# Attention and gated FFN block on eight cores: inverse denominators laid out by VectorE, layer-norm and gate steps moved, x loads moved behind weights and spread

**Profile.** How to read it: one execution, slowest core, us unless ns; L and a number is a source line. 1 busy time by engine, 2 the same in 40 slices (tenths; PEclk the granted TensorE clock), 3 DMA queues, 4 the chain that set the end, 5 groups by cost and what they waited for, 6 DMA issues and landing times.

```text
span 609.5 us, 23012 instructions; the slowest of 8 cores (605.3 to 609.5 us)
## 1 busy us (share of the span) xinstructions
PE 536.2 (88%) x9220; PEld 244.3 (40%) x9220; DVE 323.2 (53%) x641; ACT 321.2 (53%) x460; POOL 75.7 (12%) x166
## 2 busy tenths in 40 slices
PE   1785769999979799899998999899999998999992
PEld 1342234444434344344443444444444443444341
DVE  7445367895655543233444224455656555565477
ACT  3112123233646455677775777565756664665740
POOL 3101001111111111111312211001010100001014
PEclk9998789999999999999998999999999999999998
DMA  8999423244022111100735701222232346212003
GB/s 202 169 205 186 98 54 72 54 78 99 9 47 48 37 36 26 31 24 20 104 75 64 110 24 37 76 76 90 84 105 85 98 126 188 86 42 59 22 3 139
DMA packets 37579, 48.58 MB, mean 80 GB/s; under 512 B 19154, under 2 KB 25170, under 8 KB 37220
## 3 DMA queue, kind: packets, MB, share of 16 engines
q1 hardware_dynamic: 32544, 34.88, 21.6%
q0 software_dynamic: 4032, 11.03, 12.0%
q10 hardware_dynamic: 900, 1.21, 0.7%
HBM read 40.03 MB, written 8.39 MB: 79 GB/s over the span
## 4 chain that ended last, share of the span: by engine, by line
PE 68%; DVE 9%; issue 8%; DMA 7%; ACT 5%; SPq 1%; DVEq 1%; ACTq 0%; POOLq 0%
PE psF L491 41%; PE psS L582 11%; PE psO L608 8%; ACT P L765 4%; PE psS L588 4%; PE psO L639 4%; DMA wv<-w_v 3%; DMA tgT<-tg 2%; DVE rot L858 2%; DMA KT<-x 1%; DVE QO L954 1%; PE psO L627 1%; DVE rot L863 1%; PE psF L492 1%; DVE stats L820 1%
## 5 line engine op out<-in xcount | busy, mean ns | idle before, releaser
L765 ACT ACTIVATE P<-psS 128x1024 bf16<-128x1024 f32 (+1 forms) x320 | 270.0, 894 | 114.2 <-PE psS L582 61.2
L491 PE MATMUL psF<-xnT,wqk 128*32 128x512 bf16 x1536 | 131.3, 397 | 3.0 <-ACT xnT L687 1.4
L582 PE MATMUL psS<-QO,KT 64*128 64x512 bf16 (+3 forms) x640 | 104.1, 351 | 32.5 <-ACT P L765 32.0
L492 PE MATMUL psF<-xnT,wqk 128*32 128x512 bf16 x512 | 130.6, 398 | 0.0
L1086 POOL TENSOR_SCALAR_AFFINE_SELECT P<-P 128x256 bf16<-128x256 bf16 x128 | 52.9, 425 | 495.4 <-ACT P L765 495.3
L608 PE MATMUL psO<-P,VA 128*32 128x512 bf16 (+3 forms) x1272 | 87.5, 350 | 7.2 <-DVE oc L938 6.8
L491 PEld LDWEIGHTS psF<-xnT,wqk 128*32 128x32 bf16 x1536 | 49.6, 99 | 69.1 <-issue 33.2
L491 PE MATMUL psF<-wv,xnT 128*32 128x512 bf16 x768 | 62.5, 383 | 3.2 <-DMA wv<-w_v 2.1
L491 PE MATMUL psF<-wqk,xnT 128*32 128x512 bf16 x768 | 64.5, 380 | 0.6 <-DVE wv L887 0.6
L582 PEld LDWEIGHTS psS<-QO,KT 64*128 64x128 bf16 x640 | 28.7, 93 | 89.5 <-issue 84.0
L492 PE MATMUL psF<-wqk,xnT 128*32 128x512 bf16 x256 | 64.1, 381 | 0.0
(11 more groups left out here) (111 smaller groups left out, 617.0 us busy)
## 6 DMA issues: line engine op xcount, KB each, us to landing
wv<-x SPq DMA_DIRECT2D x12, 512.0 KB, 4.2
y<-wv SPq DMA_DIRECT2D x24, 256.0 KB, 2.6
QO<-x SPq DMA_DIRECT2D x8, 512.0 KB, 5.3
KT<-x SPq DMA_DIRECT2D x8, 512.0 KB, 6.0
wqk<-w_qk POOLq DMA_DIRECT2D x8, 512.0 KB, 24.5
oc<-dn SPq DMA_DIRECT2D x92, 32.0 KB, 1.9
oc<-dn SPq DMA_DIRECT2D x46, 64.0 KB, 2.0
wv<-w_v POOLq DMA_DIRECT2D x2, 1024.0 KB, 27.3
```

The lines of the kernel that those rows point to most:

```text
L491: tensor.matmul(out[lo:lo + 32, :], weights[:, lo:lo + 32], moving, start=start, stop=stop)
L492: return tensor.matmul(out[96:128, :], weights[:, 96:128], moving, start=start, stop=stop)
L582: mm = tensor.matmul(psS[:, lo + pre:lo + 512], KT[rows, kt:kt + 128], QO[rows, q + pre:q + 512], start=True, stop=not decay)
L765: scalar.activation(dst[:, :, pre:512], src[:, :, pre:512], AF.Exp, bias=-M0, scale=0.125).then_inc(a_exp, 1)
```

**Old kernel.**

| what | us |
|---|---|
| three timed runs, median (lowest to highest) | 613.38 (610.83 to 613.76) |
| the profiled execution, its own time | 611.15 |
| its span (first to last instruction), slowest core (6) | 609.5 |
| spans of the eight cores | 605.3 to 609.5 |
| busy in the span: PE / DVE / ACT / POOL | 536.2 / 323.2 / 321.2 / 75.7 |
| mean granted TensorE clock of core 6 | 0.979 |

**Reference program.**

```python
xn = (x - mean) / sqrt(var + 1e-5)                       # layer norm without weights
q, k, v = split(xn @ w_qkv)                              # 16 heads of 64
q, k = rotary(q), rotary(k)                              # for the heads with head % 4 >= 2
scores = q @ k.T / 8 + causal - e_h * |i - j| / exp(log_xi)   # decay for odd heads
s = (softmax(scores) @ v) @ w_o
gate = softmax(xn @ gate_w.T)                            # 8 experts
ffn = xn @ weight.T + (1/16) * lora(gate, xn, U, V)      # rank 16 for each expert
y = x + s * silu(ffn)
```

**Change tried.**

- `NORM_AT` puts the statistics of tiles 4 to 7 at steps 4, 5, 6, 7 instead of 1, 3, 5, 7, and those of tiles 8 to 11 two steps earlier; `NORM_LATER = 3`: the inverse deviation, `normalize_x` and the transposing DMA follow three steps after the statistics instead of one (the DMA was in the statistics' step in SP's program, waiting there).
- Gate units are finished 4 steps after their first step instead of 3, and on DVE before the evictions of the step.
- The six DMAs for each of the 23 pairs m = 8 to 30 are replaced by DVE copies at t = 3: four of 32 x 256 f32; ACT's second exponential writes both halves of the free dimension (512 columns), and where DVE made the reciprocal, a DVE copy 128 x 2 x 256 does it. The denominators' rows are `64*k + 32*h`. `normalize` of these pairs is at t = 5 for all (before 4, 7, 9 or 8); `log_den` waits for `a_rec` instead of `v_norm`.
- The loads of x tiles 4 to 7 wait for `d_wqk[5]` instead of `d_wv[0]`.
- The loads of x tiles 12 to 15 into `part_buf` are issued at the gate units 5, 7, 9 and 10.

```diff
-NORM_AT = {1: 4, 3: 5, 5: 6, 7: 7, 14: 8, 18: 9, 22: 10, 26: 11, 36: 12, 44: 13, 52: 14, 60: 15}
+NORM_AT = {4: 4, 5: 5, 6: 6, 7: 7, 12: 8, 16: 9, 20: 10, 24: 11, 36: 12, 44: 13, 52: 14, 60: 15}
+NORM_LATER = 3
+PART_AT = {5: 12, 7: 13, 9: 14, 10: 15}
@@ side_tables
-            finish[n] = first + 3
+            finish[n] = first + 4
@@
-def normalize_t(c, p):
-
-    if c == 0:
-        return 3
-    return (4 if p == 0 else 7, 9, 8)[c - 1]
+def normalize_t(m):
+
+    return 3 if direct_den(m) else 5
@@ denominators (PE)
-                        rows = slice(64 * h + 32 * k, 64 * h + 32 * k + 32)
+                        rows = slice(64 * k + 32 * h, 64 * k + 32 * h + 32)
@@ log_den (ACT)
-            if m >= 1:
-                scalar.wait_ge(v_norm, m)
             if direct_den(m):
+                if m >= 1:
+                    scalar.wait_ge(v_norm, m)
...
+                if m > NPAIR:
+                    scalar.wait_ge(a_rec, m)
@@ inverse_den (ACT)
+                scalar.wait_ge(v_norm, m)
+                scalar.activation(oc[:, 512:1024].rearrange("p (h q) -> p h q", h=2),
+                                  dn[:].rearrange("p (u q) -> p u q", u=1).broadcast_to([128, 2, 256]),
+                                  AF.Exp, bias=0.0, scale=-1.0).then_inc(a_rec, 1)
@@ DVE
+        def spread_inverse(m):
+
+            if reciprocal_on_dve(m):
+                vector.wait_ge(v_rec, 2 * (m - (8 * NC - 9)) + 2)
+                vector.wait_ge(v_norm, m)
+                vector.tensor_copy(oc[:, 512:1024].rearrange("p (h q) -> p h q", h=2),
+                                   dn[:].rearrange("p (u q) -> p u q", u=1).broadcast_to([128, 2, 256])
+                                   ).then_inc(v_both, 1)
+                vector.wait_ge(v_both, m - (8 * NC - 9) + 1)
+            else:
+                vector.wait_ge(a_rec, m + 1)
+            for k in range(2):
+                even, odd = slice(64 * k, 64 * k + 32), slice(64 * k + 32, 64 * k + 64)
+                vector.tensor_copy(oc[odd, 512:768], oc[even, 512:768])
+                last = vector.tensor_copy(oc[even, 768:1024], oc[odd, 768:1024])
+            last.then_inc(v_spread, 1)
@@ DVE, in step s
+            while gates < NT and FINISH_AT[UNIT_AT["g", gates, 0]] <= s:
+                finish("g", gates, 0)
+                gates += 1
             while handled < min(UNITS_BY[s], NUNIT - 2):
                 evict(handled, *todo[handled])
                 handled += 1
-            if s - 1 in NORM_AT:
-                normalize_x(NORM_AT[s - 1])
...
+            if s - NORM_LATER in NORM_AT:
+                normalize_x(NORM_AT[s - NORM_LATER])
@@ SP
-                if i == 9:
-                    sync.wait_ge(pe_fill, UNIT_AT["f", 7, 1] + 1)
-                    for j in range(12, NT):
-                        sync.dma_start(part_buf(j), x_t[j]).then_inc(d_part[j - 12], 16)
...
+                if i in PART_AT:
+                    j = PART_AT[i]
+                    sync.wait_ge(pe_fill, UNIT_AT["f", 3 if j < 14 else 7, 1] + 1)
+                    sync.dma_start(part_buf(j), x_t[j]).then_inc(d_part[j - 12], 16)
...
-        sync.wait_ge(d_wv[0], 16)
+        sync.wait_ge(d_wqk[5], 16)
...
-            if s in NORM_AT:
-                transpose_x(NORM_AT[s])
-            if t == inverse_t(c) + 1 and s > 3 and not direct_den(NPAIR * c + p - 1):
-                spread_inverse(NPAIR * c + p - 1)
+            if s - NORM_LATER in NORM_AT:
+                transpose_x(NORM_AT[s - NORM_LATER])
```

More of the change, by code:

```diff
@@ L279 @@
 INV_AT = (1, 2)
-SPREAD = ((0, 0, 0, 32), (0, 32, 0, 64), (0, 96, 32, 32), (1, 0, 64, 32), (1, 32, 64, 64), (1, 96, 96, 32))
+SPREAD_T = 3
 def inverse_t(c):
     return 2 if c else 1
-def normalize_t(c, p):
-    if c == 0:
-        return 3
-    return (4 if p == 0 else 7, 9, 8)[c - 1]
+def normalize_t(m):
+    return 3 if direct_den(m) else 5
 def diag_before(c, p, t):
@@ L431, in build @@
     d_part = [sem(f"d_part{k}") for k in range(4)]
-    d_den = sem("d_den")
+    v_spread = sem("v_spread")
+    v_both = sem("v_both")
     v_wm = sem("v_wm")
@@ L751, in inverse_den @@
             scalar.wait_ge(a_den, m + 1)
-            den = oc[:, 512:1024] if direct_den(m) else dn[:]
-            scalar.activation(den, den, AF.Exp, bias=0.0, scale=-1.0).then_inc(a_rec, 1)
+            if direct_den(m):
+                den = oc[:, 512:1024]
+                scalar.activation(den, den, AF.Exp, bias=0.0, scale=-1.0).then_inc(a_rec, 1)
+            else:
[3 more added lines that the diff above has]
+                                  AF.Exp, bias=0.0, scale=-1.0).then_inc(a_rec, 1)
         side = sigmoids()
@@ L770, in scalar_program @@
                 inverse_den(NPAIR * c + p - 1)
-            if s - 1 in NORM_AT:
-                inverse_deviation(NORM_AT[s - 1])
+            if s - NORM_LATER in NORM_AT:
+                inverse_deviation(NORM_AT[s - NORM_LATER])
             while gates < NT and FINISH_AT[UNIT_AT["g", gates, 0]] <= s:
@@ L939, in unload @@
             if reciprocal_on_dve(m):
+                if m == 8 * NC - 9:
+                    vector.wait_ge(a_rec, m)
+                else:
+                    vector.wait_ge(v_both, m - (8 * NC - 9))
                 vector.tensor_copy(dn[:], psO[:, 512:768]).then_inc(v_oc, 1)
@@ L952, in normalize @@
             else:
-                vector.wait_ge(d_den, 96 * (m - NPAIR + 1))
+                vector.wait_ge(v_spread, m - NPAIR + 1)
             vector.tensor_tensor(QO[:, lo:lo + 512], oc[:, 0:512], oc[:, 512:1024],
@@ L1013, in vector_program @@
                 handled += 1
-            if s - 1 in NORM_AT:
-                normalize_x(NORM_AT[s - 1])
-            while gates < NT and FINISH_AT[UNIT_AT["g", gates, 0]] <= s:
-                finish("g", gates, 0)
-                gates += 1
+            if s - NORM_LATER in NORM_AT:
+                normalize_x(NORM_AT[s - NORM_LATER])
             while finished < handled and (todo[finished][0] == "g"
@@ L1025, in vector_program @@
                 reciprocals(NPAIR * c + p - 1, INV_AT.index(t))
-            if t == normalize_t(c, p) and s > 3:
+            if t == SPREAD_T and s > 3 and not direct_den(NPAIR * c + p - 1):
+                spread_inverse(NPAIR * c + p - 1)
+            if s > 3 and t == normalize_t(NPAIR * c + p - 1):
                 normalize(NPAIR * c + p - 1)
@@ L1119, in transpose_x @@
                 load_x(i + 4)
[L1121 to L1129, removed]
         def load_res(j):
```

**Estimate beforehand.** PE bounds the kernel, with time to be had in chunk 0 and early chunk 1. Terms -10.9 - 8.9 + 1.5 + 0.5 + 1.8 - 1.6 = -17.6 us gave 593.5 profiled, 595.8 as median; range 584 to 608.

**Outcome.** Change in run time: -1.7%.

The changed kernel takes 602.37 us (median of 4 runs, 601.55 to 603.20), the kernel before 612.92 us beside it. The ratio is 0.983, 95% interval 0.980 to 0.986. So it is faster by 1.7%, 10.6 us, where 17.6 us were forecast. In some executions the cores of a die run at a lower granted clock and take several per cent longer; the medians and ratios here leave these out (with its one such run e1's median is the 595.6 us of which later expectations speak).

The account below looks back on a forecast made before the run.

Parts of the forecast that it names:

- The ring at tiles 4 to 7: Chunk 0: PE, ACT and DVE wait for each other; 22.6 us go, a 6.9 us x-data wait and 1.9 clock come.
- The wait for the transpose at q10: Iteration 12: PE waits for tile 7, normalized in step 10 behind a rotary eviction; new wait of 2.9 us.
- Tiles 8 to 11: Later in chunk 0: no term of their own; ACT was to meet the variance ready three steps later.
- Chunk 1: Chunk 1: two stalls go, 3.9 us, and waits behind `normalize` go, 2.6 and 2.4 us; sum -8.9 us.
- The copies: DVE, 23 pairs: four copies of 0.3 us each, 28 us in all, covered beside PE; 1.5 us on the path.
- Rival 3: DVE's program becomes the bound, copies delaying evictions in each of 23 pairs: slower, 617 us; chance 0.07.
- Gate 1: Steps 195 to 196: the copies of m = 23 stand before its finish; PE's 1.18 us `tgT` wait grows by 1.8.
- The other gates: DVE: the finish 4 steps on, ahead of evictions, stands almost where it stood; no cost except at gate 1.
- Part loads: Gate 10, near 511.60 us: spreading the four loads frees the queue and removes PE's 1.59 us wait; -1.6 us.
- Rival 2: Early stretch: waits for x replace most of the old ones, the clock falls twice, transposes queue; 608.6 us, chance 0.15.
- Rival 4: ACT stands at the same place for another reason, chunk 0's direct `log_den` awaiting `normalize`; 612 us, chance 0.05.
- The signs: If right: ACT's L692 waits nearly gone, PE busy over 0.85 in 36 to 97 us, one 7 us stall, among others.

Follow-up runs that it names:

- e1: The changed kernel with the statistics of x tiles 8 to 11 at steps 14, 18, 22, 26 as before the change: 595.18 us, ratio 0.970.
- e3: The changed kernel with the loads of x tiles 4 to 7 issued after w_v's first half again: 600.73 us, ratio 0.978.
- e9: e5 with the loads of x tiles 4 to 7 waiting for `d_wqk[5]` again: 588.77 us, ratio 0.964.
- e5: e1 with statistics of tiles 4 to 7 at steps 3 to 6 and their loads after w_v's first half: 586.97 us, ratio 0.958.
- e2: The changed kernel with the inverse denominators laid out by six DMAs per pair again, with old waits, normalize steps and rows: 605.46 us, ratio 0.987.
- e10: The kernel before the change with the inverse denominators' part alone (DVE copies, normalize at t = 5, new log_den waits): 615.70 us, ratio 1.008.
- e4: The changed kernel with gate units finished 3 steps after their first step and behind the evictions again: 603.62 us, ratio 0.983.
- e7: e1 with the four loads of x tiles 12 to 15 together at f 9 as before the change: 597.78 us, ratio 0.976.
- e6: e1 with gate unit 1 alone finished at step 195 instead of 196, ahead of the DVE copies: 590.71 us, ratio 0.965.

**Why the prediction was right or wrong.**

The direction and the range of 584 to 608 us held, and 602.4 lies just inside the forecast's 589 to 603. The size was 17.6 us against 10.6. The large miss has one name, the tiles 8 to 11; chunk 1 and the clock at `q10` are smaller ones.

- **The ring at tiles 4 to 7** (predicted -22.6 with the clock, +6.9 and +1.9 for a new wait): the size right, the reason of the new wait wrong. Steps 0 to 12 are 15.1 us shorter; forecast was 13.8. The new wait is 5.7 us in three pieces, not one of 6.9. I let DVE wait for x data until 63 us. Tile 6 landed at 59.9 (41.9 + 18.0), but DVE came to it only at 59.5 and waited 0.61 us. What holds PE is what stands on DVE ahead of the evictions: the statistics of tile 4, then those of tiles 5 and 6, then those of tile 7 with `normalize_x` of tile 4 and the pair's end. e3 and the cores without a wait for x show this, e9 that the data bind where DVE asks one step earlier. That the wrong reason gave nearly the right sum is luck.

```profile
60.10 0.69 DVE L829 BATCH_NORM_STATS2 stats<-KT 128x6 f32<-128x512 f32 x1 [0.61 <-DMA KT<-x]
```

- **The wait for the transpose at q10** (2.9 us): 3.79 us, its place and reason as said. Its clock fall was not in the sum; e5 takes most of the wait and the fall away and gives 4.9 us in steps 12 to 36.
- **Tiles 8 to 11**: the step that failed. The part on x tiles covered them with the words that ACT meets the variance ready, and priced DVE's side for tiles 4 to 7 alone. Their move to t = 0 cost 5.7 us of stalls more than before (8.22 against 2.53) and the clock beside them; e1 gives 8.4 us back in steps 12 to 36, and its median is 7.2 us below that of the changed kernel. With 7.2 us for this term the sum would have come to -10.4, beside 10.6 measured; that it meets so well is partly luck, as chunk 1 and `q10` were each 2 us off the same way and other terms the other way.
- **Chunk 1** (-8.9): 6.6 us. The two stalls of 1.97 us became 1.22 and 1.26, each with 0.52 behind it, so they did not go but shrank. The split was wrong too: I gave 3.9 us to the three steps and 5.0 to the denominators; e2 and e10 show that neither brings anything alone.
- **The copies** (0.3 us each, 28 us, covered, 1.5 us on the path): right, apart from what gate 1 pays behind them. Groups by shape of the kernel after (busy us, mean ns, idle before):

```profile
L973 DVE COPY oc<-oc 32x256 f32<-32x256 f32 x46 | 13.7, 299 | 2.8 <-ACT oc L760 1.3
L974 DVE COPY oc<-oc 32x256 f32<-32x256 f32 x46 | 13.6, 295 | 0.6
L965 DVE COPY oc<-dn 128x512 f32<-128x512 f32 x8 | 3.4, 421 | 0.7 <-DVE dn L958 0.7
```

  The Trainium skill's page "VectorE: DVE Perf Modes" (sections on the 2x mode and on the TRN2 errata) led to an estimate of 0.29 us, and this trace agrees with 0.295 to 0.299. Rival 3 fell: chunk 3's steps 208 to 300 are not longer (153.2 us), and against e2 the copies cost 0.7 us in steps 96 to 192 and 0.4 us there. In steps 192 to 208, where gate 1 stands behind them, it is 3.8 us.
- **Gate 1** (wait from 1.18 us to 3.0): 4.24 us and a clock fall, together 2.3 us in the column 192-208 (1.8 predicted). DVE's timeline after shows the order of which the prediction spoke, copies from 371.70 to 373.41 and then the gate:

```profile
371.70 0.43 DVE L965 COPY oc<-dn 128x512 f32<-128x512 f32 x1 [0.17 <-DVE dn L958]
...
373.12 0.29 DVE L974 COPY oc<-oc 32x256 f32<-32x256 f32 x1
373.44 0.16 DVE L924 TENSOR_REDUCE gst<-gu 128x1 f32<-128x8 f32 x1
```

- **The other gates** (0, "with one exception"): a second exception stands near 550 us, and what the part saves in steps 208 to 300 was in no term (see e4).
- **Part loads** (-1.6): right in kind, the wait near 511 us is gone. The 1.59 us were core 6's; before the change five other cores had 0.24 to 1.32 us and two none, and e7's column gives 1.0. **The denominators' row order** (0) was not tried alone; e10 and e2 contain it and show nothing that would need it.
- **Rival 2** forecast 608 with the early gain eaten. In kind it was near the truth, as nine tenths of the gain up to step 12 were eaten by step 36, but by DVE's order and the wait at `q10`, hardly by late x.
- **Rival 4**: the direct `log_den` of chunk 0 does wait longer for `normalize`, 45.8 us in sum and 10.0 at the longest on the slowest core (28.2 and 6.0 before), but PE's waits for ACT fell from 32.0 to 9.7 us all the same.
- **The signs**: of those named for being right, ACT's waits at the variance are not all but gone, and PE is busy 49.98 of 61 us from 36 to 97 us, 0.82 and not over 0.85. Before, then after:

```profile
ACT mvv L692 <- DVE mvv L827: 63.4, 14, 11.0
```
```profile
ACT mvv L693 <- DVE mvv L836: 19.1, 12, 3.7
```

What stays open: how much of each cell of the table is a clock fall, since these shift between executions and cores; which piece of the denominators' part gives chunk 1 its gain; and whether the gates' part gains or loses in sum, which e4's total could not tell.

**What to carry to other kernels.**

When an operation is moved to a fixed number of steps after another, list for every moved instance what already stands in its old and its new step on that engine, the periodic work of the pair's end above all; here four instances were priced and four others, with the same edit, landed on it. Two waits in one ring can each look worthless when removed alone. An engine's wait that disappears from the list without its neighbour's wait shrinking may only have moved to the next line, as two thirds of ACT's did from the gate to the tanh. And small waits spread over a long stretch count: those for the exponential in chunk 3 were no longer than 0.5 us each, and e4 loses 2.3 us there. A wait read from one core can be that core's alone.

**What was not expected of the hardware.**

The granted clock turned small stalls into larger losses. In e5 against e1, PE's wait at `q10` was 3.3 us shorter on the slowest cores and steps 12 to 36 became 4.9 us shorter; in e1 the clock had fallen to half there (1.2 instead of 2.4 GHz) for 3.4 to 6.8 us on every core, in e5 on none. The cores of e6 show the price side by side: the three whose clock fell near 365 us, for 3.4 us, take 29.5 to 30.1 us for steps 192 to 208, the five others 27.8 to 28.0 us, while their waits at f 1 differ by 0.9 us at most (2.01 to 2.60 against 1.69 to 1.90 us). On the slowest core of the changed kernel half clock began at 87.1 us and lasted 6.8 us beside the stall of 3.79 us that ended at 88.11, and began at 107.6 us and lasted 3.4 us behind the one of 2.95 us that ended at 106.81.
